# Adjacency in eight transfers behind the fifth group of x, in a graph attention layer

**Profile.** How to read it: one execution, slowest core, us unless ns; L and a number is a source line. 1 busy time by engine, 2 the same in 40 slices (tenths; PEclk the granted TensorE clock), 3 DMA queues, 4 the chain that set the end, 5 groups by cost and what they waited for, 6 DMA issues and landing times.

```text
span 70.5 us, 1035 instructions; the slowest of 8 cores (67.1 to 70.5 us)
## 1 busy us (share of the span) xinstructions
PE 45.9 (65%) x254; PEld 32.8 (47%) x254; DVE 47.8 (68%) x259; ACT 39.5 (56%) x140; POOL 4.3 (6%) x15
## 2 busy tenths in 40 slices
PE   0003889999999969999999790899999500030000
PEld 0003579999999947973344150344538300020000
DVE  0069759999998049399986922999815797965800
ACT  3303694858599316998395694298021466993000
POOL 5000000700000002000000130000000000000400
PEclk9999999999999999999999999999999955555555
DMA  0797983098989999999997950000000000000040
GB/s 0 212 231 174 286 284 150 8 149 149 195 112 139 153 149 158 139 149 149 149 167 139 195 102 5 0 0 0 9 0 0 0 0 0 0 0 9 0 158 9
DMA packets 2025, 6.92 MB, mean 98 GB/s; under 512 B 224, under 2 KB 736, under 8 KB 1760
## 3 DMA queue, kind: packets, MB, share of 16 engines
q0 software_dynamic: 288, 4.19, 39.1%
q1 hardware_dynamic: 1584, 2.49, 12.7%
q10 hardware_dynamic: 144, 0.13, 0.5%
HBM read 10.75 MB, written 0.26 MB: 156 GB/s over the span
## 4 chain that ended last, share of the span: by engine, by line
DMA 55%; PE 14%; ACT 8%; DVE 8%; SPq 4%; issue 3%; POOL 1%; DVEq 1%; ACTq 0%
DMA sb_raw<-adj 43%; DMA sb_xs<-x 12%; PE bank L812 9%; SPq L205 3%; PE bank L853 2%; PE bank L858 2%; ACT L366 2%; ACT L360 2%; ACT sb_sg L363 2%; DVE sb_arena L553 2%; PE bank L818 1%; POOL sb_raw L235 1%; DVE sb_e L672 1%; DVE sb_arena L544 1%; DVE sb_junk L644 1%
## 5 line engine op out<-in xcount | busy, mean ns | idle before, releaser
L812 PE MATMUL bank<-sb_arena 128*128 128x512 bf16 x64 | 18.2, 426 | 2.4 <-DVE sb_arena L553 2.1
L784 PEld LDWEIGHTS bank<-sb_probe,sb_zT 128*128 128x128 f32 x64 | 14.5, 333 | 0.3 <-DVE sb_probe L415 0.3
L784 PE MATMUL bank<-sb_probe,sb_zT 128*128 128x24 f32 x64 | 14.1, 375 | 0.3 <-DVE sb_probe L415 0.3
L777 PE MATMUL bank<-sb_idf,sb_z 128*128 128x128 f32 x32 | 9.0, 433 | 7.2 <-DVE sb_z L398 7.2
L553 DVE TENSOR_SCALAR sb_arena<-sb_raw,sb_pw 128x512 bf16<-128x512 bf16 x32 | 10.0, 343 | 3.8 <-DMA sb_raw<-adj 3.8
L275 ACT ACTIVATE sb_arena<-sb_z 128x127 f32<-128x127 f32 x30 | 8.8, 297 | 6.1 <-DVE sb_z L398 6.1
L307 ACT ACTIVATE sb_full<-sb_z,sb_gs 128x127 f32<-128x127 f32 x32 | 10.1, 387 | 3.1 <-DVE sb_arena L544 2.5
L812 PEld LDWEIGHTS bank<-sb_arena 128*128 128x128 f16 x64 | 6.5, 108 | 11.4 <-issue 6.2
L394 DVE BATCH_NORM_STATS2 sb_stats<-sb_xs 128x6 f32<-128x128 f32 x32 | 8.0, 281 | 4.2 <-DMA sb_xs<-x 4.2
L777 PEld LDWEIGHTS bank<-sb_idf,sb_z 128*128 128x128 f32 x32 | 6.6, 233 | 8.0 <-issue 7.4
L398 DVE TENSOR_SCALAR sb_z<-sb_xs,sb_nmean 128x128 f32<-128x128 f32 x32 | 7.7, 281 | 0.0
(11 more groups left out here) (124 smaller groups left out, 55.5 us busy)
## 6 DMA issues: line engine op xcount, KB each, us to landing
sb_raw<-adj POOLq DMA_DIRECT2D x2, 2048.0 KB, 23.8
sb_xs<-x SPq DMA_DIRECT2D x7, 256.0 KB, 8.0
sb_w_all<-weights SPq DMA_DIRECT2D x1, 257.0 KB, 5.7
out<-sb_res SPq DMA_DIRECT2D x2, 128.0 KB, 2.6
sb_xs<-x ACTq DMA_DIRECT2D x1, 128.0 KB, 3.4
sb_xs<-x SPq DMA_DIRECT2D x1, 128.0 KB, 3.2
```

The source lines that it names most:

```text
L777: last = pe.transpose(pZT[g % 2][:, t * P:(t + 1) * P], z[:, g * GT + t, :], idf[:, :])
L784: last = pe.matmul(pProbe[t // (TILES // 2)][:, t % (TILES // 2), :], zT[:, g % 2, k * P:(k + 1) * P], probe[:, :], start=True, stop=True)
L812: return pe.matmul(pAgg[:, :], features, edges, start=start and t == 0, stop=stop and t == TILES - 1)
```

**Starting point.**

| | us |
|---|---|
| time, median of 3 runs | 74.19 (72.74 to 74.26) |
| profiled execution, its own time | 72.27 |
| span of its slowest core (6) | 70.5 |
| spans of all cores | 67.1 to 70.5 |
| VectorE busy | 47.8 (68%) |
| TensorE busy | 45.9 (65%) |
| ScalarE busy | 39.5 (56%) |
| GpSimd busy | 4.3 (6%) |

**Reference program.**

```python
h = jnp.maximum(_layernorm(x), 0.0)              # x: 4096 x 128
Wx = logmap0(h)[:, 1:] @ W_gcn                   # per-row scale, then 127 x 127
h = logmap0(proj(expmap0([0, Wx]))) @ W_att
e = h @ a_att[:F_] + (h @ a_att[F_:]).T          # 4096 x 4096
att = softmax(jnp.where(adj > 0, e, MASK_FILL))  # adj: int32, 4096 x 4096
emb = proj(elu(att @ h))
out = x + expmap0(sigmoid(logmap0(emb)))
```

**Modification.** The adjacency goes in eight transfers of four tiles each, all issued one after the other when the fifth group of x (index 4) has landed. `AT`, the tiles of a transfer, falls from 16 to 4, so `masks` waits at every fourth tile, and each partition's row in a transfer is a quarter as long. In the epilogue the last of the four result tiles, which GpSimd made in two steps, is made by VectorE like the others, and the first store is released at tile 1 and the second at tile 3 without a wait for GpSimd. The skipped general path works by groups of four tiles.

```diff
-ADJ_PARTS, ADJ_AFTER, EDGES_AFTER = 2, 6, 0
+ADJ_PARTS, ADJ_AFTER = 8, 4
 AT = TILES // ADJ_PARTS
...
-        gzT, rows_max, diag = zT[:, 0, 0:P], aggS, zT[:, 1, :]
+        gzT, rows_max, diag = zT[:, 0, :], aggS, zT[:, 1, :]
...
                     sp.wait_ge(res_ready, 2 * turn + half + 1)
-                    if half:
-                        sp.wait_ge(pool_res_ready, turn + 1)
...
             pool.wait_ge(x_in[ADJ_AFTER], 16)
-            edges(0)
-            pool.wait_ge(z_ready, (EDGES_AFTER + 1) * GT)
-            edges(1)
+            for n in range(ADJ_PARTS):
+                edges(n)
...
-            def last_tile(turn):
-
-                t = OWN - 1
-                pool.wait_ge(sg_ready, 2 * turn + 2)
-                pool.wait_ge(esh_ready, turn + 1)
-                step(pool.tensor_tensor(sg[:, t, 1:F], sg[:, t, 1:F], esh[:, t:t + 1].to_broadcast([P, F - 1]),
-                                        ALU.mult))
-                pool.tensor_tensor(res[:, t, 1:F], sg[:, t, 1:F], xs[:, t, 1:F], ALU.add).then_inc(pool_res_ready, 1)
-
-            last_tile(0)
-            pool.wait_ge(flag_ready, 1)
-            general = pool.value_load(flag[0:1, 0:1])
-            with pool.If(general > 0):
-                last_tile(1)
...
-                for t in range(OWN - 1):
+                for t in range(OWN):
                     last = dve.scalar_tensor_tensor(res[:, t, 1:F], sg[:, t, 1:F], esh[:, t:t + 1], xs[:, t, 1:F],
                                                     ALU.mult, ALU.add)
-                    if t >= HALF - 1:
+                    if t % HALF == HALF - 1:
                         last.then_inc(res_ready, 1)
```

More of the change, by code:

```diff
@@ L176, in layer @@
         s2_ready, einv_ready, n_ready, exp_ready = sem("s2_ready"), sem("einv_ready"), sem("n_ready"), sem("exp_ready")
-        esh_ready, pool_res_ready = sem("esh_ready"), sem("pool_res_ready")
+        esh_ready = sem("esh_ready")
         res_ready, stored = sem("res_ready"), sem("stored")
@@ L727, in _ @@
             with dve.If(general > 0):
[L729 to L736, removed]
+                for g in range(GROUPS):
+                    dve.wait_ge(gen_zT_made, g + 1)
+                    dve.tensor_copy(gzT, bank[2][:, :]).then_inc(gen_zT_ready, 1)
+                    dve.wait_ge(gen_len_made, g + 1)
+                    step(dve.tensor_copy(h[:, :, :], bank[3][:, :].rearrange("p (t f) -> p t f", f=F)))
+                    step(dve.tensor_tensor(junk[:, :, 1:F], h[:, :, 1:F], h[:, :, 1:F], ALU.mult))
+                    dve.tensor_reduce(n2[:, group(g)], junk[:, :, 1:F], AX.X, ALU.add).then_inc(gen_len_used, 1)
+                dve.wait_ge(gen_len_used, GROUPS)
                 step(dve.tensor_tensor(n2[:, :], n2[:, :], c[:, :], ALU.mult))
@@ L868, in _ @@
                 pe.wait_ge(res_ready, 2)
[L869 to L875, removed]
+                for g in range(GROUPS):
+                    if g:
+                        pe.wait_ge(gen_len_used, g)
+                    for k in range(GT):
+                        last = pe.transpose(bank[2][:, k * P:(k + 1) * P], z[:, g * GT + k, :], idf[:, :])
+                    last.then_inc(gen_zT_made, 1)
+                    pe.wait_ge(gen_zT_ready, g + 1)
+                    for k in range(GT):
+                        last = pe.matmul(bank[3][:, k * F:(k + 1) * F], gzT[:, k * P:(k + 1) * P], wg_s, start=True,
+                                         stop=True)
+                    last.then_inc(gen_len_made, 1)
                 pe.wait_ge(gen_max_ready, 1)
```

**Effect.** The kernel now needs 5.5% less time.

The kernel after takes 69.1 us (median of 4 runs, 68.86 to 69.59). The kernel before took 73.95 us in the same comparison (4 runs, 72.74 to 74.26). The ratio is 0.9445, with a 95% interval from 0.930 to 0.959, so the change makes the kernel faster by 5.6%, or 4.1 us (from 69.1 / 0.9445 = 73.2 us). Some executions are disturbed (the cores of one die show a lower granted clock and take longer): medians and ranges here are over all executions, while ratios and mean spans leave the disturbed ones out. The profiled execution took 68.88 us; its slowest core is core 3 with a span of 67.1 us, and the eight spans lie between 65.5 and 67.1 us (before: 67.1 to 70.5 us).

The account below looks back on a forecast made before the run. VectorE's pace behind its adjacency waits was taken as the bound: 3.8 us vanish on core 6, another core then ends last, so the slowest span falls 2.5 us; 2.7 us off 74.2 gives 71.5 us, between 69.7 and 73.3 us.

Parts of the forecast that it names:

- Both waits vanish, 3.8 us on core 6: VectorE's waits for adjacency tiles 0 and 16 on core 6 should vanish: 1.20 + 2.59 = 3.8 us.
- The change starts the stream about 1.5 us earlier: The adjacency stream starts two groups of x sooner, about 1.5 us earlier; counted together with smaller chunks towards removing both waits.
- The slowest core is then another one, near 68 us: Without the waits another core ends last: core 4 near 68.2 us; the slowest span falls from 70.5 to about 68.
- The lesson of core 0: Core 0 waits only 0.5 us for the adjacency and already ends at 67.1 us, before the change.
- The epilogue gives nothing: At the end, three result tiles take 1.37 us beside GpSimd, four at 0.34 us the same; only the first store leaves earlier.
- its base of 74.2 us: Timed runs of the kernel before, most of them above the profiled execution; the forecast took 2.7 us from them.
- priced that at 0.2 us: The slowest span was to fall 2.5 us; 2.7 us was taken from timed runs, most of them above the profiled execution.
- The way to slower: Last three x groups share DMA engines with adjacency rows, land late, VectorE starves: 3 to 4 us lost, about 76 us.

**Why the prediction was right on the waits and wrong on the epilogue.**

**The main cause.** VectorE no longer waits for the adjacency. Before, on the slowest core, it waited 1.20 us for tile 0 and 2.59 us for tile 16 as each belonged to a transfer of 16 tiles. With eight transfers of four tiles no core waits, and from the maximum of the first scores to the last low half it takes 20.7 us on every core, against 21.2 to 24.6 us before; on the slowest core of each that is 24.60 - 20.68 = 3.92 us, in the mean over the eight cores 2.0 us. The second cause is hardly smaller: the epilogue without GpSimd. From the first result instruction to the end the mean over the cores falls from 5.6 to 4.2 us. Each made alone takes about as much off the time: the eight transfers 1.3% (ratio 0.987, 0.972 to 1.002), the new epilogue 1.6% (ratio 0.984, 0.969 to 0.999); both intervals are wide, but the means over all cores and executions agree (spans of 68.0 and 67.8 us, against 69.1 us).

**"Both waits vanish, 3.8 us on core 6": right.** With eight transfers and everything else as before, no core waits. The last part was forecast to land at about 42 us and be wanted at about 44.5 us; in the kernel after it is issued at 15.3 us on core 3 and takes up to 26.1 us, so it lands by 41.4 us, and its first mask starts at 45.8 us.

**"The change starts the stream about 1.5 us earlier": so it did, but it is worth nothing here.** GpSimd's wait for x fell from 10.2 to 11.7 us to 8.1 to 10.0 us. The kernel after with the start put back behind the seventh group takes 68.91 us, its cores end at 65.5 to 66.6 us, and none waits. With eight transfers and the old epilogue, the early and the late start have mean spans of 67.9 and 68.0 us. With two large transfers the early start alone took 0.7 us off (ratio 0.990), and 2.7 us of waits stayed on one core. The prediction had put the two edits in one sum and said nothing of which carries it; the size of the transfers does.

**"The slowest core is then another one, near 68 us": right in kind.** The lesson of core 0, which waited 0.5 us and ended at 67.1 us, held. Spans now differ by the landing of the weight matrices (5.6 to 6.8 us after its issue) and by the tail (3.9 to 4.4 us). The slowest, 67.1 us, is 0.9 us under the forecast, as much as the epilogue took off. That the two agree so closely is partly luck: on that core the weight matrices took 6.8 us to land, the longest of the eight, and such a landing changes between executions (on core 1 6.6 us before, 5.7 us after).

**"The epilogue gives nothing": wrong, and this is the step that failed.** The prediction weighed VectorE's time alone: three tiles in 1.37 us beside GpSimd, and four at 0.34 us in the same. The timelines of the kernel before (core 6), then of the kernel after (core 3), show two errors:

```profile
65.28 1.37 DVE L719 SCALAR_TENSOR_TENSOR sb_res<-sb_sg,sb_esh,sb_xs 128x127 f32<-128x127 f32 x3
65.31 0.40 POOL L254 TENSOR_TENSOR sb_sg<-sb_sg,sb_esh 128x127 f32<-128x127 f32 x1 [24.20 <-DVE sb_esh L714]
65.79 0.45 POOL L256 TENSOR_TENSOR sb_res<-sb_sg,sb_xs 128x127 f32<-128x127 f32 x1
66.41 0.82 SPq L216 DMA_DIRECT2D out<-sb_res  x2
```

```profile
62.78 1.12 DVE L701 SCALAR_TENSOR_TENSOR sb_res<-sb_sg,sb_esh,sb_xs 128x127 f32<-128x127 f32 x4
63.41 0.86 SPq L214 DMA_DIRECT2D out<-sb_res  x2
```

First, the four tiles take 1.12 us and not 1.37 us, as the records of neighbouring instructions overlap: 1.37 us was read from first start to last end, and four times 0.34 us counts the overlap again. Second, it left out what the stores wait for. It allowed an earlier first store and gave it no worth, but the second store leaves right behind the first, 0.5 us later, in either kernel. With GpSimd in the epilogue the first leaves 1.2 us and the second 1.7 us after the first result instruction, and the second lands 3.0 to 4.0 us later (kernel before, eight cores); without it they leave after 0.7 and 1.2 us and the second lands after 2.3 to 2.8 us.

Half a microsecond of it has its mechanism in the rows. The first store waits for tiles 0 and 1. VectorE makes them in 1.11 us (65.28 to 66.39 us) while GpSimd makes its two steps, one instruction taking 575 ns and the other 608 ns, and in 0.60 us in the kernel after; the third tile, begun after GpSimd's last step has ended, takes 339 ns. The Trainium skill, page "SBUF — State Buffer", section "SBUF: two separate sides", has a rule for this: an instruction of VectorE with two SBUF inputs and a GpSimd instruction that reads SBUF exclude one another on a shared pair of ports, so that "the other fully blocks". The trace agrees in direction: VectorE loses 0.51 us beside 0.85 us of GpSimd's work. Which engine held the ports when, it does not show.

Why the second store also lands later is open. GpSimd's last step ends before that store is issued (65.79 + 0.45 = 66.24 us, against 66.9 us). GpSimd's wait and branch at the end, put back without its two steps, left the tail at 4.0 to 4.4 us on six of eight cores. On the other two the second store took 3.9 us to land, and with the new epilogue alone it took 3.7 us on one core, so a late landing also comes without GpSimd's steps, only more seldom.

**The time.** The forecast was 71.5 us, 2.7 us under its base of 74.2 us, in a range from 69.7 to 73.3 us; measured were 69.1 us, below that range. The direction was right and the size too small: the time fell by 4.9 us between the medians and by 4.1 us by the ratio. 0.9 to 1.4 us of what was missing is the epilogue. The rest lies at least in part in the base. The profiled execution of the kernel before took 72.27 us, less than each timed one (72.74 us and up), and fell by 3.4 us to the 68.88 us of the kernel after. In later comparisons the kernel before took 72.69 and 71.77 us, while the kernel after with only its start moved back took 68.91 us. Whether the timed executions of before had longer waits than the profiled one is not shown; the prediction priced that at 0.2 us.

**The way to slower: it did not happen.** Adjacency rows beside the last groups of x could have starved VectorE. Its wait for x is 4.2 us on the slowest core, before and after, and 3.5 to 4.5 us on the eight cores after (3.9 to 4.9 us before). The Trainium skill has the rule that could have made it happen: each DMA engine takes turns between the queues that have work, a packet at a time (page "DMA: Bandwidth & Descriptors", section "Queues, rings and completion order"). The statistics of the last tile began at 21.9 us, long after x had landed (issued by 4.5 us, at most 8.7 us to landing), so sharing cost nothing that counts. The maximum of the first scores starts at 20.0 us plus the time that the weight matrices take to land (5.3 to 6.9 us) on all sixteen cores of the two traces, and their transfer is issued at 2.1 us in both kernels, ahead of any adjacency.

**Given back.** 0.28 us of the gain went between the last low half and the result (14.89 to 15.17 us). VectorE and ScalarE no longer stop, so TensorE is the engine that runs behind (it has 64% of the chain that ended last). Its timeline in the kernel before (core 6), then in the kernel after (core 3):

```profile
48.66 2.11 PE L812 MATMUL bank<-sb_arena 128*128 128x512 bf16 x9
```

```profile
43.78 4.48 PE L794 MATMUL bank<-sb_arena 128*128 128x512 bf16 x20
48.10 0.94 PE L800 MATMUL bank<-sb_iqp,sb_arena 128*128 128x2 f16 x32
48.90 1.02 PE L794 MATMUL bank<-sb_arena 128*128 128x512 bf16 x4
```

In the kernel after it ends the twenty matmuls at 48.26 us, 0.74 us after the last low half (47.52 us); before, the two were 0.47 us apart (50.77 and 50.30 us).

**What to carry to other kernels.**

A wait for a large transfer is mostly a wait for tiles that are not needed yet: compare when each tile is wanted with when a stream cut into pieces would bring it, before starting the stream earlier. Here the cut removed all waits and the early start added nothing that could be seen. Work given to another engine at the very end is to be judged by when the stores leave and land, not by the time of the engine that it relieves; and a row of overlapping instructions is read from first start to last end on both sides of a comparison. And on eight cores the sum is made for each of them, as the one that waits longest drops back among the others: with the epilogue as it was, no more waits anywhere took 1.0 us off the time by the ratio, although the slowest core of the kernel before had waited 3.8 us.

**What was not expected of the hardware.**

Rows a quarter as long did not slow the stream. The two large transfers took the DMA engines for 39.1% of 70.5 us = 27.6 us, the eight for 40.5% of 67.1 us = 27.2 us.

Eight issues cost GpSimd 4.4 us in a row (541 to 702 ns each, from 11.5 us on), and VectorE's statistics beside them stayed at 284 ns in the median, as before.

The landing of the second store of 128 KB, 2.3 to 2.8 us in the kernel after, took 2.9 to 5.0 us on cores where GpSimd had worked on the last tile, in all four kernels with the old epilogue. Without that work it took over 3 us on three cores of the 32 profiled (3.7 to 3.9 us). Its cause is open.
